# Experts' tiles of 128 slots, weights carried with the rows, gathers that add, shared blocks first

**Profile.** The page is one execution under the profiler, slowest core; times in us unless marked ns, Lnnn a source line. Parts: engine busy times, 40 slices in busy tenths (PEclk is TensorE's granted clock), DMA queues, the critical chain, the costliest instruction groups (busy, mean ns, idle before and its releaser), DMA issues. The chain is left out here.

```text
span 1056.9 us, 23949 instructions
## 1 busy us (share of the span) xinstructions
PE 856.9 (81%) x8133; PEld 530.5 (50%) x8133; DVE 721.8 (68%) x1386; ACT 549.6 (52%) x1033; POOL 584.6 (55%) x674
## 2 busy tenths in 40 slices
PE   4989888898898878888888258788889878888875
PEld 2555555555555444444444147777775434344442
DVE  1457676676876689876877237777435888778785
ACT  3565455454656454544544125555555665656454
POOL 6254565645741237778877124444446766667562
PEclk8999898898998899999999769999999999999897
DMA  4042433514200012222222148899981111121111
GB/s 139 13 190 69 178 106 115 187 36 175 65 9 2 7 26 56 51 55 52 54 57 54 22 99 205 202 208 196 200 173 31 42 37 48 38 55 41 42 38 36
DMA packets 148878, 90.03 MB, mean 85 GB/s; under 512 B 89073, under 2 KB 141489, under 8 KB 146737
## 3 DMA queue, kind: packets, MB, share of 16 engines
q1 hardware_dynamic: 140592, 72.03, 26.4%
q0 software_dynamic: 8192, 16.79, 5.7%
HBM read 25.07 MB, written 44.04 MB: 65 GB/s over the span
## 5 line engine op out<-in xcount | busy, mean ns | idle before, releaser
L856 ACT ACTIVATE v_z<-ps 128x512 f32<-128x512 f32 (+1 forms) x256 | 151.9, 593 | 247.6 <-PE ps L1583 145.0
L628 POOL TENSOR_TENSOR k_st<-w_in,q_st 88x512 f16<-88x512 f32 (+1 forms) x124 | 146.8, 1184 | 208.8 <-ACT q_st L862 185.3
L862 ACT ACTIVATE q_st<-w_in 128x512 f16<-128x512 f32 (+1 forms) x256 | 159.6, 624 | 75.3 <-DVE w_in L1204 70.6
L1182 DVE TENSOR_TENSOR v_z<-v_z,ps 128x512 f32<-128x512 f32 x176 | 120.6, 685 | 58.7 <-PE ps L1583 52.9
L637 POOL DMA_INDIRECT slot_rows_in<-xrow,sum_r x128 | 131.7, 1029 | 36.5 <-issue 34.8
L1581 PE MATMUL ps<-x2t_hi,w_hi 128*128 128x512 f16 x384 | 150.0, 391 | 1.9 <-DVE v_z L1182 1.7
L1583 PE MATMUL ps<-x2t_hi,w_lo 128*128 128x512 f16 x384 | 149.8, 390 | 0.0
L1582 PE MATMUL ps<-x2t_lo,w_hi 128*128 128x512 f16 x384 | 149.7, 390 | 0.0
L648 POOL DMA_INDIRECT stage<-slot_rows_out,sum_r x128 | 126.7, 990 | 36.9 <-issue 30.8
L1581 PE MATMUL ps<-q_st,w_hi 128*128 128x512 f16 x184 | 72.9, 396 | 73.5 <-POOL k_st L628 38.3
L954 DVE TENSOR_REDUCE negmax<-ps 128x8 bf16<-128x1024 f32 x64 | 78.3, 1223 | 74.8 <-PE ps L1356 70.8
(11 more groups left out here) (190 smaller groups left out, 1803.9 us busy)
## 6 DMA issues: line engine op xcount, KB each, us to landing
slot_rows_in<-xrow SPq DMA_DIRECT2D x16, 1024.0 KB, 7.2
w_in<-w_all_dram SPq DMA_DIRECT2D x48, 184.0 KB, 3.2
slot_rows_out<-x2tf SPq DMA_DIRECT2D x16, 256.0 KB, 2.5
slot_rows_out<-xn SPq DMA_DIRECT2D x16, 256.0 KB, 3.4
slot_rows_out<-o_t SPq DMA_DIRECT2D x16, 256.0 KB, 2.9
slot_rows_out<-v_st SPq DMA_DIRECT2D x16, 256.0 KB, 2.7
stage<-w_hi SPq DMA_DIRECT2D x176, 8.0 KB
p_s<-w_lo SPq DMA_DIRECT2D x176, 8.0 KB
```

The lines of the kernel that those rows point to most:

```text
L628: g.tensor_tensor(h_lo[at[0], at[1], :], h_f[at[0], at[1], :], h_hi[at[0], at[1], :], ALU.subtract).then_inc(s_hl, 1)
L856: a.activation(sg[rows, k, :], bank(k)[rows, :], ACT.Silu).then_inc(s_sg, 1)
L862: a.activation(h_hi[rows, k, :], h_f[rows, k, :], ACT.Copy).then_inc(s_hh, 1)
L1182: v.tensor_tensor(gu[:, k, :], sg[:, k, :], bank(2 + k), ALU.mult).then_inc(s_gup, 1)
```

**Timings so far.**

- median of 3 runs: 1058.65 us (1056.86 to 1062.69)
- profiled execution: 1059.04 us, span 1056.9 us
- PE busy: 856.9 us (81%)
- DVE busy: 721.8 us (68%)
- ACT busy: 549.6 us (52%)
- POOL busy: 584.6 us (55%)
- q0 (indirect DMAs of GpSimd): 16.79 MB, 5.7% of 16 engines' span, 60 us
- q1 (DMAs of SyncE): 72.03 MB, 26.4%

**Task.**

```python
x = x + attention(layernorm(x), ctx, ctx, mask, ...)
# ffn on h = layernorm(x), 4096 tokens
scores = sigmoid(h @ gate_w.T); topk_idx = ...        # 8 of 64, from the 4 best of 8 expert groups
topk_w = 2.5 * scores[topk_idx] / sum(scores[topk_idx])
rw = zeros(T, 64).at[arange(T)[:, None], topk_idx].add(topk_w)
expert_out = vmap(lambda g, u, d: silu(h @ g.T) * (h @ u.T) @ d.T)(Wg, Wu, Wd)   # inner width 88
routed = einsum('eth,te->th', expert_out, rw)
shared = silu(h @ Sg.T) * (h @ Su.T) @ Sd.T           # inner width 176
x = x + routed + shared
```

**Change tried.** Tiles have 128 slots instead of 256, four to a group, and there are 48 groups instead of 64. The routing weights of all 64 experts, split into two f16 halves, are columns of the rows that are scattered (384 instead of 256 columns), and the transposed load brings them as a third block. A further product with a selector puts each slot's weight on all inner rows, and DVE multiplies it into the hidden values. The gathers add straight into the residual, so that ScalarE's scaling and DVE's sums are gone. The eight shared blocks stand ahead of the groups. Of the dense low halves GpSimd makes one in eight instead of one in four, DVE the others. The start of a transposed load waits for the new product of four groups earlier. PE reads three registers for each tile instead of two. 18 instead of 16 transfers of 1 MB clear the slots.

```diff
-SL = 256
+SL = 128
...
-N_GROUPS = DM // 2 * RB
-N_SHARED = N_GROUPS + NGR
-N_LAST = N_SHARED + SC * RS
+N_SHARED = DM // 2 * RB
+N_GROUPS = N_SHARED + SC * RS
+N_LAST = N_GROUPS + NGR
...
+RC = 2 * D + 2 * NE
+ZR = NT * SL * RC // (128 * ST * 2 * D)
...
-            return m is None or j < RS or (j - RS) % RU == RU - 1
+            return m is None or j < RS or (j - RS) % (2 * RU) == 2 * RU - 1
...
             def load_group(g):
-                wait(sp, s_u, N_GROUPS + g - XB + 1 if g >= XB else 0)
+                wait(sp, s_we, g - XB + 1)
                 sp.dma_start_transpose(xt_b[:, g % XB, :, :], xs[g * CT:(g + 1) * CT, :]).then_inc(s_xl[g % XB], 16)
...
             def gather(i, k):
-                if i == 0 and k == 0:
-                    pool.wait_ge(s_d, N_SHARED)
+                if i % (ST // 2) == 0 and k == 0:
+                    pool.wait_ge(s_sx, SC)
                     for b in range(XB):
                         pool.wait_ge(s_yst[b], 16 * (NGR // XB))
-                if k == 0:
-                    wait(pool, s_cmb, i - XB + 1)
+                wait(pool, s_gat[i], 16 * k)
                 done = i * TK + k
-                g.indirect_dma_start(gbuf[:, i % XB, k, :], None, ys[:, :],
-                                     bass.IndirectOffsetOnAxis(ap=idx[:, done:done + 1], axis=0)).then_inc(s_gat[i % XB], 16)
+                g.indirect_dma_start(x2[:, i * D:(i + 1) * D], None, ys[:, :],
+                                     bass.IndirectOffsetOnAxis(ap=idx[:, done:done + 1], axis=0),
+                                     compute_op=ALU.add).then_inc(s_gat[i], 16)
...
             def sparse_sum_weights(c):
 
                 mine = bass.ds(c * CB, CB)
+                carry_wait("marks")
                 v.tensor_scalar(m_all[:, mine, :], rest[:, :, :], PICKED, None, ALU.is_equal).then_inc(s_msk, 1)
-                link(v.scalar_tensor_tensor(rw_all[:, mine, :], rest[:, :, :], PICKED, score[:, :, :],
-                                            ALU.is_equal, ALU.mult))
-                carry_wait("kept")
-                link(v.tensor_reduce(wsum[:, :], rw_all[:, mine, :], AX.X, ALU.add))
-
-            def sparse_weigh_experts(c):
-
-                mine = bass.ds(c * CB, CB)
-                link(v.tensor_scalar(wsum[:, :], wsum[:, :], 1e-20, None, ALU.add))
-                link(v.reciprocal(wsum[:, :], wsum[:, :]))
-                v.scalar_tensor_tensor(rw_all[:, mine, :], rw_all[:, mine, :], ROUTED_SCALE,
-                                       wsum[:, :].unsqueeze(2).to_broadcast([128, CB, NE]),
-                                       ALU.mult, ALU.mult).then_inc(s_rwa, 1)
+                sum_weights()
...
             def weigh_experts(c):
-                wait(dve, s_rwt, c - SC)
+                if isinstance(c, int) and c >= SC:
+                    wait(dve, s_rwt, c - SC)
                 carry_wait("weigh")
                 link(v.tensor_scalar(wsum[:, :], wsum[:, :], 1e-20, None, ALU.add))
                 link(v.reciprocal(wsum[:, :], wsum[:, :]))
                 link(v.scalar_tensor_tensor(rw[:, :, :], rw[:, :, :], ROUTED_SCALE,
                                             wsum[:, :].unsqueeze(2).to_broadcast([128, CB, NE]), ALU.mult, ALU.mult))
-                link(v.tensor_copy(rwcat[:, :, 0, :], rw[:, :, :]))
-                v.tensor_tensor(rwcat[:, :, 1, :], rw[:, :, :], rwcat[:, :, 0, :], ALU.subtract).then_inc(s_rw, 1)
+                if isinstance(c, int) and c >= SC:
+                    high_, low_, made = rwcat[:, :, 0, :], rwcat[:, :, 1, :], s_rw
+                else:
+                    mine = bass.ds(c * CB, CB)
+                    high_, low_, made = xrow[:, mine, 2 * D:2 * D + NE], xrow[:, mine, 2 * D + NE:RC], s_rwa
+                    carry_wait("weights kept")
+                link(v.tensor_copy(high_, rw[:, :, :]))
+                v.tensor_tensor(low_, rw[:, :, :], high_, ALU.subtract).then_inc(made, 1)
...
+            def hidden_of_slots(n):
+                rows, k = rows_of(n), n % 2
+                wait_product(dve, n)
+                wait_low(dve, n - 2)
+                dve.wait_ge(s_we, n - N_GROUPS + 1)
+                v.tensor_tensor(h_f[rows, k, :], gu[rows, k, :], bank(6 + k)[rows, :], ALU.mult).then_inc(s_h, 1)
...
-            def row_weights(i, step):
...
...
-            def combine(i):
-                at = slice(i * D, (i + 1) * D)
-                dve.wait_ge(s_gw, i + 1)
-                wait(dve, s_xo, i)
-                v.tensor_reduce(sum8, gbuf[:, i % XB, :, :].rearrange("p k d -> p d k"), AX.X, ALU.add).then_inc(s_cmb, 1)
-                dve.wait_ge(s_cmb, i + 1)
-                dve.wait_ge(s_sx, i // CB + 1)
-                v.tensor_tensor(x2[:, at], x2[:, at], sum8, ALU.add).then_inc(s_xo, 1)
...
-            def weigh_rows(i):
...
...
+                if g == 0:
+                    pe.wait_ge(s_yc, DM // 2)
+                if g == 1:
+                    pe.wait_ge(s_fin, DM // 2)
+                wait(pe, s_h, n - 1)
+                for i in range(TG):
+                    at = slice(i * SL, (i + 1) * SL)
+                    ins = t.matmul(bank(6 + k)[0:EI, at], pick[:, bass.ds(numbers[i], 1)].to_broadcast([128, EI]),
+                                   xt_b[:, g % XB, 2, at], start=True, stop=True)
+                ins.then_inc(s_we, 1)
...
-                for k, size in enumerate((EI, D)):
+                for k, size in enumerate((EI, D, 1)):
```

More of the change, by code:

```diff
@@ L58 @@
 DM = NC - SC
-N_GROUPS = DM // 2 * RB
-N_SHARED = N_GROUPS + NGR
-N_LAST = N_SHARED + SC * RS
+N_SHARED = DM // 2 * RB
+N_GROUPS = N_SHARED + SC * RS
+N_LAST = N_GROUPS + NGR
 NI = N_LAST + DM // 2 * RB
 XB = 4
-ZR = NT * SL // (128 * ST)
-CHAIN_FIRST, CHAIN_SECOND, CHAIN_INNER = 4, 20, 25
+RC = 2 * D + 2 * NE
+ZR = NT * SL * RC // (128 * ST * 2 * D)
+ZL = ZR // (NC - 3)
+ZF = ZR - ZL * (NC - 3)
+CHAIN_FIRST, CHAIN_SECOND, CHAIN_INNER = 4, 20, 27
 def wait(eng, sem, value):
@@ L125, in build @@
         m_all = sb("m_all", [128, ST, NE], F16)
-        rw_all = sb("rw_all", [128, ST, NE], F32)
-        xrow = sb("xrow", [128, ST, 2 * D], F16)
+        xrow = sb("xrow", [128, ST, RC], F16)
         wd_hi = stage[:, :].bitcast(F16)
-        lists_s = sb("lists_s", [128, 128 + 128 + NE + NE + 2], F16)
+        lists_s = sb("lists_s", [128, 128 + 128 + NE + NE + NE + 3], F16)
         tri_h, ones_h = lists_s[:, 0:128], lists_s[:, 128:256]
         ahead, upto = lists_s[0:NE, 256:256 + NE], lists_s[0:NE, 256 + NE:256 + 2 * NE]
-        steps = lists_s[0:NE, 256 + 2 * NE:256 + 2 * NE + 2]
+        pick = lists_s[:, 256 + 2 * NE:256 + 3 * NE]
+        steps = lists_s[0:NE, 256 + 3 * NE:256 + 3 * NE + 3]
         tables_s = sb("tables_s", [NE, NT + NJ], F32)
@@ L138, in build @@
         passed = sb("passed", [NE, NT], F16)
-        off_i = sb("off_i", [1, 2, NT], I32)
+        off_i = sb("off_i", [3, NT], I32)
         x_in, m_in = staged(0, CT, F32, D), staged(CT, CT, I32, T)
@@ L191, in build @@
         key = sel_s[:, :, :, :].rearrange("p a j t -> p (a j t)").bitcast(F32).rearrange("p (i e) -> p i e", e=NE)
-        xt_b = xrow[:, :, :].rearrange("p i d -> p (i d)").rearrange("p (k h t) -> p k h t", k=XB, h=2)
+        xt_b = xrow[:, :, :].rearrange("p i d -> p (i d)").rearrange("p (k h t) -> p k h t", k=XB, h=3)
         y_b = (x2tf[:, :].rearrange("p (b d) -> p b d", b=CB), xn2, o_t, v_st)
-        eq_a, eq_b = (scored[:, 2 * i:2 * i + 2].rearrange("p a b e -> p (a b) e") for i in range(2))
         v8 = ones_z[:, 0:ST * TK].rearrange("p (i k) -> p i k", k=TK)
-        idx, w8 = sum_r[:, 0, :].bitcast(I32), sum_r[:, 1, :]
-        gbuf = wd_hi[:, :].bitcast(F32).rearrange("p (r k d) -> p r k d", r=XB, k=TK)
-        sum8 = cmp_b[:, :, :].rearrange("p b e -> p (b e)")[:, 0:D]
+        idx = sum_r[:, 0, :].bitcast(I32)
         h_hi, h_lo = (st.rearrange("p k j t -> p k (j t)") for st in (q_st[:, :, :, :], k_st[:, :, :, :]))
@@ L264, in build @@
         s_sx = sem("shared_added")
-        s_w8 = sem("row_weights_found")
-        s_gat = [sem(f"rows_gathered_{k}") for k in range(XB)]
-        s_gw, s_cmb, s_xo = sem("rows_weighted"), sem("rows_summed"), sem("sparse_output_made")
+        s_we = sem("slot_weights_spread")
+        s_gat = [sem(f"rows_gathered_{i}") for i in range(ST)]
         s_so = sem("sparse_output_stored")
@@ L300, in build @@
         ROW_UNITS = (1, 2, 5, 6)
-        COMBINE = [min(NI + 1, N_LAST + 6 + (i + 1) * (2 * RB - 4) // ST) for i in range(ST)]
         MAIN, TAIL = (bank(6), s_b6), (bank(7), s_b7)
@@ L321, in grouped @@
         def grouped(n):
-            return N_GROUPS <= n < N_SHARED
+            return N_GROUPS <= n < N_LAST
         def dense_at(n):
@@ L327, in dense_at @@
                 return DM // 2 + (n - N_LAST) // RB, (n - N_LAST) % RB
-            return (n // RB, n % RB) if n < N_GROUPS else (None, None)
+            return (n // RB, n % RB) if n < N_SHARED else (None, None)
         def direct(n):
```

(102 more changed lines are left out.)

**Estimate beforehand.** The prediction took DMA to bound the group stage and faster dense blocks to shorten the last stage: 1058.65 - 22 - 3 - 23 - 2 + 2 = 1011 us, range 988 to 1038.

**After the run.** Change in run time: +6.2%.

| | before | after |
|---|---|---|
| median | 1058.41 us (4 runs) | 1124.49 us (4 runs, 1122.48 to 1125.8) |
| ratio to before | | 1.062, 95% interval 1.059 to 1.065 |
| profiled execution | 1059.04 us, span 1056.9 us | 1125.8 us, span 1124.0 us |
| first to last gate/up product of the groups | 619.2 to 789.4: 170.2 us | 628.3 to 850.4: 222.1 us |
| shared blocks behind the groups | to 810.3: 20.9 us | none |

The kernel is 66 us slower. By span: groups start 9.1 us later, the group stage takes 51.9 us more, the shared blocks behind it save 20.9, the last dense stage takes 31.9 more, the tail 4.9 less; the sum is +67.1 us.

A forecast was written before the change was run, and what follows sets the result against it.

The forecast's parts named there:

- The shared blocks run in the gap before the groups: Between first dense blocks and groups: groups still start near 615 us, eight shared blocks run in the idle gap, -22 us.
- DMA sets the group stage: Group stage: DMA limits the transposed loads, 48 groups at 3.5 us each, 168 us instead of 171, -3 us.
- The DMA sum: Group stage: (2.25 + 0.9) us of DMA work per group x 48 = 151 us, against 154 before.
- the sentence on the other side: Group stage, way to slower: twelve register reads per group, 5 us a group, 240 us, time 1080 us; chance slower 0.04.
- The last dense stage loses its combining: Last dense stage: DVE loses reductions and adds, ScalarE its scalings; 92 blocks at 2.35 us each give -23 us.
- The sum's pace before: Last dense stage before the change: 105 matmuls in 30 us, taken as 2.60 us a dense block.
- The attention stage costs +2 us: Attention stage: splitting the weights and clearing more rows delay SyncE's copies, +2 us.
- The tail: End of the kernel: the last combine ahead of the last output goes, -2 us.

**Why the prediction was wrong.**

The prediction was 1011 us, 988 to 1038; the kernel took 1124.49 us. The change's main loss is in TensorE's own queue in the group stage. Ahead of each pair of groups it reads 24 registers instead of 8 and stands still for 2.1 to 2.4 us instead of 0.9 to 1.2 us; and with tiles of 128 columns and one more product with a run-time column, the work on column addresses, hidden before, stands between the products. With the registers of two tiles read once, which takes away the reads and nearly all of the address work, the kernel took 1044.82 us, 79.7 us less. The second loss is of like size: the adding gathers fill GpSimd's queue, and without the add the kernel took 1053.41 us, 71.1 us less.

- **The shared blocks run in the gap before the groups, -22 us: right.** SyncE's copies still end just ahead of the first transposed load (622.1 and 623.6 us), and the 20.9 us behind the groups are gone.
- **DMA sets the group stage, 3.5 us a group, -3 us: the step that failed.** It took 4.6 us a group, +51.9 us, at a DMA share of 0.63. The DMA sum itself came out near: with reads and address work away a group takes 3.0 us at a share of 1.04, where the sum had 3.15 before a margin (it took 2.4 us of DMA work for a group before; 2.66 us at a share of 0.95 are 2.5, which gives 3.3). What failed was to take DMA for the limit, to leave the twelve register reads per group out of the sum and put them in the sentence on the other side, at 5 us a group, with a chance of 0.04, and to put the address work at nothing without a reason. The pauses were in the trace of before (1.05 to 1.11 us a pair), where two reads of four registers took 382 ns each. What could not be read there is the address work: with 256 columns tiles began 0.33 us apart, with no gap between products; with 128 columns they begin 0.24 us apart where the products need 0.17. As an estimate from the trace of after, the pauses take 24 x 2.2 = 53 us of the stage and the address work 24 x 2.9 = 70 us. With the third register replaced by a constant the stage took 180.5 us, 41.6 us less: about 21 us by pauses of 1.4 to 1.5 us and about 22 us by the selector's address work. How the rest splits no run shows. The lower granted clock, 0.85 in the stage, is no cause: pairs of groups with and without slow products took 9.42 and 9.46 us. The Trainium skill, "TensorE: Matmul & The Clock Gate", section "HAM oscillation — how this bites in real kernels", describes loops whose idle gaps put the array back to the slow clock on every turn. Here 17 of 22 pairs had slow products, 0.107 us apart against 0.055 us, which agrees with its two levels, but they cost this stage no time.
- **The last dense stage loses its combining, -23 us: wrong in sign, +31.9 us.** DVE and ScalarE did get their time back, DVE being busy 161.19 us of 255 after and 189.43 us of 233 before. But I took the new gather to cost GpSimd what the old one did (945 ns). It takes 1550 ns and 0.3 us between two, and 128 of them with twelve low halves fill 254 of 255 us. With gathers that overwrite the stage took 196.1 us, 36 us less than before the change, so the expected gain was there and larger than I said; the add took it and 32 us more. That DVE makes more of the low halves cost nothing: with all of them on DVE a dense block took 2.07 us. The sum's pace before, 2.60 us a block, was that of one window; over the whole stage it was 232.1 / 92 = 2.52 us.
- **The attention stage costs +2 us: it was +9.1 us by the start of the groups, and its cause stays open.** SyncE needs 2263 ns instead of 358 ns to issue a transfer that clears slots (its source is now rows of 512 bytes in 768), and GpSimd waited 13.7 us for weights whose loads stand behind them in SyncE's queue. In the five other kernels with 18 such transfers the groups started between 617.3 and 628.6 us, against 628.3 in this one, and for the most part the earlier, the higher the granted clock of the first 300 us (0.98 at 617.3, 0.96 at 623.6, 0.92 at 628.6). But that doesn't explain the 9.1 us: before had 0.93 in this stretch, this kernel 0.92. With tiles of 256 slots, six more such transfers and 0.93 they started at 634.9 us. No kernel without these transfers was tried.
- **The tail, -2 us: right in kind,** it was -4.9 us.

The gains of both cures, 151 us, are more than the 66 us by which the kernel is slower, since the moved shared blocks, the fewer groups and the freed DVE do bring their gain, and the reads were not free before either. Whether both cures add up was not tried.

**What to carry to other kernels.**

Count the register reads and the address work in an engine's own queue when tiles get smaller or a third run-time value is added: they stand in order with the work and are no wait on anything in the profile ("issue"). Address work that hides behind products of 256 columns can stand open behind products of 128. A lower granted clock beside such pauses is no proof that it costs time: compare stretches with the same work at both levels first. And when an experiment takes away run-time values, count in its trace what else went with them. When work moves into a DMA's add, price the new kind of issue and add up the whole queue of the engine that issues it, with whatever other work stands in that queue; one operation in eight behind it is enough to tie the whole stage to its pace.

**What the runs showed of the hardware.**

- A read of eight registers from a tile took TensorE's queue 592 ns, one of four 333 to 382 ns in the median. The Trainium skill, "DMA: Bandwidth & Descriptors", section "Latency and other measured facts", gives a floor of about 600 ns for such a load; the traces here have 326 ns, so the floor doesn't hold for four values.
- With column addresses from registers, tiles of three products began 0.24 us apart with 128 columns (0.17 us with addresses fixed) and 0.33 us apart with 256 columns, where nothing showed. At 2.4 GHz four selector products of 128 columns took 0.60 and 0.75 us with run-time columns, 0.22 us with a constant one.
- An indirect gather of 128 rows of 512 bytes took GpSimd 1550 ns with an add, 947 ns without one. The records of GpSimd's own subtraction of 128x512 are longer beside the adding gathers, 1744 ns instead of 1165 ns, but they start before the gather's record ends. From the start of the gather before to the start of the gather after all twelve take 2.89 to 2.90 us, against 1.86 us between two gathers, so a subtraction adds 1.04 us to the queue; without the add it is 2.30 against 1.25 us in the median, 1.05 us. The Trainium skill, "DMA: Bandwidth & Descriptors", section "SWDGE vs HWDGE vs iDMA", has adding transfers issued by GpSimd alone, so this cost can't be handed to SyncE; no run here tried it.
- TensorE's granted clock over the group stage doesn't follow from the pauses alone: 0.85 with 2.1 to 2.4 us ahead of each pair, 0.94 with 1.4 to 1.5 us, 0.99 with tiles of 256 slots and pauses mostly of 0.9 to 1.8 us; but also 0.97 and 0.91 in the two kernels without reads, where TensorE waited for transposed loads in turns of up to 2.7 and 3.0 us. What else decides stays open.
